# Row block 0 of the second sweep moved into turn 7, second sweep in visits with three banks, later merges, first units reordered

**Profiler page.** One profiled execution on the slowest core, in us unless ns is written; L12 is line 12 of the kernel. 1 busy time (PEld: TensorE's weight loads), 2 busy tenths in 40 slices (PEclk: granted clock), 3 DMA queues, 4 the chain that ended last, 5 costly groups with the idle time before them and its releaser, 6 DMA issues.

```text
span 630.7 us, 7427 instructions
## 1 busy us (share of the span) xinstructions
PE 605.3 (96%) x2662; PEld 481.6 (76%) x2662; DVE 473.7 (75%) x748; ACT 284.1 (45%) x380; POOL 4.7 (1%) x13
## 2 busy tenths in 40 slices
PE   6999989999999999999999999999999999999982
PEld 4887778778867887788778868887788878887861
DVE  5999779768857975785568555766489577899984
ACT  5654434534252244223522262225233474687873
POOL 0000000000000000000000000000000000000000
PEclk8999999999999999999999999999999999999997
DMA  8966744643533454334424433344355656899940
GB/s 310 367 224 213 226 137 145 200 142 114 183 136 114 135 168 133 134 125 142 133 102 133 134 133 116 119 134 135 100 167 169 216 171 236 293 342 341 391 177 33
DMA packets 32853, 112.30 MB, mean 178 GB/s; under 512 B 3952, under 2 KB 4592, under 8 KB 32816
## 3 DMA queue, kind: packets, MB, share of 16 engines
q1 hardware_dynamic: 31968, 109.73, 51.5%
q0 software_dynamic: 560, 1.84, 0.7%
q10 hardware_dynamic: 288, 0.26, 0.2%
HBM read 109.71 MB, written 2.10 MB: 177 GB/s over the span
## 4 chain that ended last, share of the span: by engine, by line
PE 87%; DVE 7%; ACT 3%; issue 2%; DMA 1%; SPq 0%; ACTq 0%; DVEq 0%
PE sum L634 21%; PE sum L636 20%; PE sum L635 20%; PE mlp L649 7%; PE ah L634 5%; PE ah L636 5%; PE ah L635 5%; PE mix L658 2%; DVE x_lo L412 2%; DVE a_lo L412 1%; ACT a_hi L288 1%; PE mix L641 1%; DVE rowacc L429 1%; DMA part<-x 1%; PE sum L715 1%
## 5 line engine op out<-in xcount | busy, mean ns | idle before, releaser
L288 ACT ACTIVATE a_hi<-raw 128x1024 fp32r<-128x1024 f32 x151 | 158.1, 1057 | 263.3 <-PE ah L636 148.6
L412 DVE TENSOR_TENSOR a_lo<-raw,a_hi 128x1024 fp32r<-128x1024 f32 x151 | 183.8, 1222 | 120.1 <-ACT a_hi L288 119.5
L634 PE MATMUL sum<-a_hi,x_hi 128*128 128x512 f32 x512 | 211.1, 412 | 3.6 <-DVE a_lo L412 3.6
L636 PE MATMUL sum<-a_hi,x_lo 128*128 128x512 f32 x512 | 200.7, 392 | 0.0
L635 PE MATMUL sum<-a_lo,x_hi 128*128 128x512 f32 x512 | 200.4, 391 | 0.0
L429 DVE TENSOR_TENSOR rowacc<-rowacc,raw 128x1024 f32<-128x1024 f32 x120 | 146.2, 1218 | 0.1
L634 PEld LDWEIGHTS sum<-a_hi,x_hi 128*128 128x128 f32 x512 | 96.9, 189 | 29.2 <-issue 9.1
L635 PEld LDWEIGHTS sum<-a_lo,x_hi 128*128 128x128 f32 x512 | 97.0, 189 | 24.2 <-issue 5.0
L636 PEld LDWEIGHTS sum<-a_hi,x_lo 128*128 128x128 f32 x512 | 96.8, 189 | 21.1
L412 DVE TENSOR_TENSOR x_lo<-raw,x_hi 128x1024 fp32r<-128x1024 f32 x48 | 57.3, 1218 | 12.8 <-ACT x_hi L288 12.7
L288 ACT ACTIVATE x_hi<-raw 128x1024 fp32r<-128x1024 f32 x48 | 47.8, 1056 | 8.1 <-PE ah L636 7.1
(11 more groups left out here) (73 smaller groups left out, 419.3 us busy)
## 6 DMA issues: line engine op xcount, KB each, us to landing
raw<-adj SPq DMA_DIRECT2D x199, 512.0 KB, 3.4
res<-x SPq DMA_DIRECT2D x7, 256.0 KB, 7.5
part<-x SPq DMA_DIRECT2D x7, 256.0 KB, 7.7
out<-res POOLq DMA_DIRECT2D x7, 256.0 KB, 5.3
wts<-weights SPq DMA_DIRECT2D x1, 576.0 KB, 4.8
raw<-adj SPq DMA_DIRECT2D x2, 256.0 KB, 3.6
out<-res SPq DMA_DIRECT2D x1, 256.0 KB, 2.0
res<-x ACTq DMA_DIRECT2D x1, 128.0 KB, 3.4
```

The source lines that it names most:

```text
L288: nc.scalar.activation(hi[:, c], slot(n), ACT.Copy).then_inc(s_hi, 1)
L412: nc.vector.tensor_tensor(lo[:, c], slot(n), hi[:, c].bitcast(F32), ALU.subtract).then_inc(s_lo, 1)
L634: nc.tensor.matmul(acc[:, :], w_hi[:, wc], hi[:, ac], start=first, stop=False)
L636: return nc.tensor.matmul(acc[:, :], w_lo[:, wc], hi[:, ac], start=False, stop=last)
```

**Timings so far.**

| what | value |
|---|---|
| median of 3 runs | 633.71 us (632.84 to 633.77) |
| the profiled execution's own time | 632.56 us |
| its span | 630.7 us |
| PE busy | 605.3 us (96%) |
| DVE busy | 473.7 us (75%) |
| ACT busy | 284.1 us (45%) |
| PE busy in 0 to 10, 10 to 20, 20 to 40 us | 7.59, 7.42, 20.00 us |
| granted TensorE clock in 10 to 20 us, and in 20 to 40 us | 0.66, 1.00 |
| PE busy in 560 to 600, 600 to 610, 610 to 620, 620 to 631 us | 39.48, 8.84, 7.67, 1.16 us |
| DVE busy in 20 to 40, 560 to 600, 600 to 610 us | 20.00, 39.20, 9.74 us |
| from start to start of the sweeps' matmuls, full clock | 0.23 us |
| the same from 13.1 to 18.3 us | 0.43 us |
| last matmul of the second sweep ends | 619.7 us |

**Reference program.**

```python
def _cxin_conv(x, a, eps, W, b):
    ax = a @ x
    h = ax + (1.0 + eps[0]) * ax
    for i in range(L):                      # L = 3
        h = relu(h @ W[i].T + b[i])
    return h
# first layer: both branches use the same adj
out1, out2 = _cxin_conv(x, adj, eps1, W1, b1), _cxin_conv(x2, adj, eps2, W2, b2)
x = layernorm(x + concatenate((out1, out2), axis=1) @ Wm.T + bm)
# second layer
d_inv_sqrt = sum(adj, axis=1) ** (-0.5)
x = layernorm(x + relu((d_inv_sqrt[:, None] * adj * d_inv_sqrt[None, :]) @ x @ W))
```

**Patch.** Fourteen of the sixteen units of row block 0 of the second sweep are multiplied in turn 7: one after each unit from the fifth on, and two more at its end. They accumulate in the bank `sum00`. The remaining 58 units go in visits to parts of row blocks, with three banks; each bank waits for the aggregate of the row block that had it before. Row blocks now end in the order 0, 1, 7, 2, 3, 5, 6, 4, and row block 4 still has the last eight units. Row block 1 in the `ah` bank comes first in the second sweep. Lags of the endings are set anew. In the first sweep the merge goes from half-unit 11 to 14, and the steps on DVE and ACT behind it one unit later. In turn 0 the split of adjacency unit 1 precedes those of the second x block (`x_high(2)`, `x_low(2)`).

```diff
-ROWS2 = [0, 7, 1, 6, 2, 5, 3, 4]
-UNITS2 = [(p, i, b, u) for p, i in enumerate(ROWS2) for b in range(i, NB) for u in range(UPC)]
+EXTRA = {v: [(0, (v - 4) // UPC, v % UPC)] for v in range(4, UPB)}
+EXTRA[UPB - 1] += [(0, 6, 0), (0, 6, 1)]
+VISITS2 = [(1, range(1, 7)), (2, range(2, 4)), (0, range(7, 8)), (2, range(4, 7)), (1, range(7, 8)), (3, range(3, 5)),
+           (7, range(7, 8)), (3, range(5, 6)), (2, range(7, 8)), (3, range(6, 8)), (5, range(5, 8)), (6, range(6, 8)),
+           (4, range(4, 8))]
+UNITS2 = [(i, b, u) for i, blocks in VISITS2 for b in blocks for u in range(UPC)]
...
+ROWS2 = sorted(range(NB), key=lambda i: LAST_OF[i])
+LAST = [LAST_OF[i] for i in ROWS2]
+AH2 = {0: 0, 1: 1, 2: 2, 3: 0, 7: 1, 5: 1, 6: 0, 4: 2}
...
-LAGS = [(4, 4, 9, 11, 12, 13, 16, 17, 18, 22)] * 2 + [(4, 4, 8, 10, 11, 12, 14, 15, 16, 18)] * 3 + \
-    [(4, 4, 7, 8, 9, 10, 12, 13, 14, 16), (4, 4, 6, 7, 7, 8, 8, 8, 8, 9), (1, 1, 3, 5, 6, 7, 8, 9, 10, 11)]
+LAGS = [(4, 4, 8, 10, 11, 12, 14, 15, 16, 18)] * 5 + \
+    [(4, 4, 7, 8, 9, 10, 11, 12, 12, 13), (4, 4, 6, 7, 7, 8, 8, 8, 8, 9), (1, 1, 3, 5, 6, 7, 8, 9, 10, 11)]
...
+PHASE_A = [("turn", k) for k in range(N7)]
+for v in range(UPB):
+    PHASE_A += [("turn", N7 + v)] + [("extra", x) for x in EXTRA.get(v, [])]
...
-        ah2_bank = [sum_bank[0][0], ah_bank]
+        ah2_bank = [sum_bank[0][0], ah_bank, sum_bank[1][0]]
...
                     if g == 0:
-                        if v + 2 < 2 * NB:
+                        if v == 1:
+                            x_high(2)
+                        if 0 < v < 2 * NB - 2:
                             x_high(v + 2)
...
-                    if v == 11:
+                    if v == 12:
                         square_root((g - 1) * 2 + 1)
+                    if g == NB - 1:
+                        for x in EXTRA.get(v, []):
+                            high1(x)
...
-                    if g == 0 and v + 2 < 2 * NB:
+                    if g == 0 and v == 1:
+                        x_low(2)
+                    if g == 0 and 0 < v < 2 * NB - 2:
                         x_low(v + 2)
...
-                    if v == 10:
+                    if v == 11:
                         h_add(g - 1)
                         statistics(rows(g - 1), s_ln, (g - 1) * LN_STEPS)
-                    if v == 11:
+                    if v == 12:
                         moments(s_ln, (g - 1) * LN_STEPS)
-                    if v == 12:
+                    if v == 13:
                         invert(rstd[0][:, :], (g - 1) * 2 + 1)
                         newton(rstd[0][:, :], s_ln, (g - 1) * 2 + 1)
                         h_normalise(g - 1)
-                    if v == 13:
                         h_high(g - 1)
                         h_low(g - 1)
...
+            def extra(x):
+                i, b, u = x
+                if x == EXTRA[4][0]:
+                    pe.wait_ge(s_hid, (NB - 2) * HID_STEPS + 2)
+                pe.wait_ge(s_h, b + 1)
+                pe.wait_ge(s_lo, split_count(AT[x]))
+                for half in range(UT):
+                    mm = product(ah2_bank[AH2[i]], hs_hi, hs_lo, b * JT + u * UT + half, split(IN_A[x]), half,
+                                 x == EXTRA[4][0] and half == 0, False)
+                mm.then_inc(s_used, 1)
...
-                        if h == 11:
+                        if h == 14:
                             merge(g - 1)
+                    if g == NB - 1:
+                        for x in EXTRA.get(v, []):
+                            extra(x)
...
-                if m == FIRST[p]:
-                    if p == 0:
-                        pe.wait_ge(s_hid, (NB - 2) * HID_STEPS + 2)
-                    if p == 1:
+                if m == FIRST_OF[i] and i > 0:
+                    if i == 1:
                         pe.wait_ge(s_part, NB - 1)
-                    if p >= 2:
-                        pe.wait_ge(s_agg, p - 1)
+                    elif i == 2:
+                        pe.wait_ge(s_hid, (NB - 1) * HID_STEPS + 2)
+                    else:
+                        pe.wait_ge(s_agg, ROWS2.index(BEFORE2[i]) + 1)
```

More of the change, by code:

```diff
@@ L30 @@
 TURN = [[(b, u) for b in [*range(g, NB), *range(g)] for u in range(UPC)] for g in range(NB)]
-ROWS2 = [0, 7, 1, 6, 2, 5, 3, 4]
-UNITS2 = [(p, i, b, u) for p, i in enumerate(ROWS2) for b in range(i, NB) for u in range(UPC)]
-N2 = len(UNITS2)
-FIRST = [min(m for m, x in enumerate(UNITS2) if x[0] == p) for p in range(NB)]
-LAST = [max(m for m, x in enumerate(UNITS2) if x[0] == p) for p in range(NB)]
+EXTRA = {v: [(0, (v - 4) // UPC, v % UPC)] for v in range(4, UPB)}
[4 more added lines that the diff above has]
+UNITS2 = [(i, b, u) for i, blocks in VISITS2 for b in blocks for u in range(UPC)]
+N2 = len(UNITS2)
+BLOCKS2 = sorted({(i, b) for i, b, u in UNITS2} | {(i, b) for x in EXTRA.values() for i, b, u in x})
+assert BLOCKS2 == [(i, b) for i in range(NB) for b in range(i, NB)]
+FIRST_OF = {i: min(m for m, x in enumerate(UNITS2) if x[0] == i) for i in range(NB)}
+LAST_OF = {i: max(m for m, x in enumerate(UNITS2) if x[0] == i) for i in range(NB)}
+ROWS2 = sorted(range(NB), key=lambda i: LAST_OF[i])
+LAST = [LAST_OF[i] for i in ROWS2]
+AH2 = {0: 0, 1: 1, 2: 2, 3: 0, 7: 1, 5: 1, 6: 0, 4: 2}
+BEFORE2 = {i: max((j for j in ROWS2[:ROWS2.index(i)] if AH2[j] == AH2[i]), key=ROWS2.index, default=None)
+           for i in ROWS2}
+assert all(j is None or LAST_OF[j] < FIRST_OF[i] for i, j in BEFORE2.items())
 STEP_NAMES = ("aggregate", "out", "relu", "add", "stats", "moments", "sqrt", "root", "rstd", "norm")
-LAGS = [(4, 4, 9, 11, 12, 13, 16, 17, 18, 22)] * 2 + [(4, 4, 8, 10, 11, 12, 14, 15, 16, 18)] * 3 + \
-    [(4, 4, 7, 8, 9, 10, 12, 13, 14, 16), (4, 4, 6, 7, 7, 8, 8, 8, 8, 9), (1, 1, 3, 5, 6, 7, 8, 9, 10, 11)]
+LAGS = [(4, 4, 8, 10, 11, 12, 14, 15, 16, 18)] * 5 + \
+    [(4, 4, 7, 8, 9, 10, 11, 12, 12, 13), (4, 4, 6, 7, 7, 8, 8, 8, 8, 9), (1, 1, 3, 5, 6, 7, 8, 9, 10, 11)]
 STEP_AT = [{name: LAST[p] + lag for name, lag in zip(STEP_NAMES, LAGS[p])} for p in range(NB)]
@@ L46 @@
 assert all(STEP_AT[p]["norm"] <= STEP_AT[p + 1]["norm"] for p in range(NB - 1))
+N7 = (NB - 1) * UPB
+PHASE_A = [("turn", k) for k in range(N7)]
+for v in range(UPB):
+    PHASE_A += [("turn", N7 + v)] + [("extra", x) for x in EXTRA.get(v, [])]
+NA = len(PHASE_A)
+IN_A = {k: q for q, (kind, k) in enumerate(PHASE_A)}
 SPLIT2 = [(pair, br) for pair in range(PAIRS - 1) for br in range(2)] + \
-    [(None, s) for s in range(SPLIT_SLOTS)] + [(PAIRS - 1, br) for br in range(2)]
+    [(None, (NA + s) % SPLIT_SLOTS) for s in range(SPLIT_SLOTS)] + [(PAIRS - 1, br) for br in range(2)]
 SPLIT2_SLOTS = len(SPLIT2)
-POS7 = {b: [x[0] for x in TURN[NB - 1]].index(b) for b in range(NB)}
-FREED_BY = [max(POS7[2 * pair], POS7[2 * pair + 1]) + UPC - 1 if pair is not None
-            else UPB - SPLIT_SLOTS + s for pair, s in SPLIT2]
+LAST_X = {b: IN_A[N7 + TURN[NB - 1].index((b, UPC - 1))] for b in range(NB)}
+FREED_BY = [max(LAST_X[2 * pair], LAST_X[2 * pair + 1]) if pair is not None
+            else NA - SPLIT_SLOTS + (s - NA) % SPLIT_SLOTS for pair, s in SPLIT2]
 PRE = 6
[L59 to L63, removed]
+PRE_AFTER = {q: [m for m in range(PRE) if min(FREED_BY[m] + SPLIT_SLOTS, NA - 1) == q] for q in range(NA)}
+STREAM = []
+for q in range(NA):
+    STREAM += [PHASE_A[q]] + [("sweep2", m) for m in PRE_AFTER[q]]
 STREAM += [("sweep2", m) for m in range(PRE, N2)]
-AT1 = {k: n for n, (kind, k) in enumerate(STREAM) if kind == "turn"}
+AT = {k: n for n, (kind, k) in enumerate(STREAM) if kind != "sweep2"}
 AT2 = {k: n for n, (kind, k) in enumerate(STREAM) if kind == "sweep2"}
@@ L186, in split2 @@
             return x_hi[s], x_lo[s], slice(pair * UNIT, (pair + 1) * UNIT)
-        def free1(k):
-            return k - SPLIT_SLOTS + 1
         def free2(m):
             if m < SPLIT2_SLOTS:
-                return N7 + FREED_BY[m] + 1
-            return N1 + m - SPLIT2_SLOTS + 1
+                return FREED_BY[m] + 1
+            return NA + m - SPLIT2_SLOTS + 1
         def loads(n):
@@ L234, in _ @@
                 else:
-                    p, i, b, u = UNITS2[k]
+                    i, b, u = UNITS2[k] if kind == "sweep2" else k
                     source = i * UPB + b * UPC + u
@@ L290, in high1 @@
             def high1(k):
-                high(AT1[k], free1(k), split(k))
+                high(AT[k], IN_A[k] - SPLIT_SLOTS + 1, split(IN_A[k]))
             def high2(m):
@@ L296, in sums_out @@
             def sums_out(m):
-                act.wait_ge(s_used, (m + 1) * UPB)
+                act.wait_ge(s_used, IN_A[(m + 1) * UPB - 1] + 1)
                 for br in range(2):
@@ L328, in _ @@
                         high1(k)
-                    if g == NB - 1:
-                        for m in PRE_AFTER[v]:
-                            high2(m)
+                    for m in PRE_AFTER[IN_A[k]]:
+                        high2(m)
                     if g == 0:
-                        if v + 2 < 2 * NB:
```

(57 more changed lines are left out.)

**Effect.** Run time stayed within half a per cent, down by 0.44%.

The changed kernel takes 630.46 us (median of 6 runs, 628.95 to 631.43), the kernel before, run beside it, 632.88 us (632.31 to 633.77). The ratio is 0.9956, 95% interval 0.9942 to 0.997: faster by 0.44%, 2.8 us of 632.9; the two medians lie 2.4 us apart. The forecast was 628.0 us.

A forecast was written before the change was run, and what follows sets the result against it. TensorE was taken to bound the kernel, busy 605 of 631 us. The terms summed as 633.7 - 6.5 - 3 + 1.5 + 1.6 + 1 = 628.3 us; predicted 628.0 us, from 623.0 to 632.0.

The forecast's parts named there:

- Merges: First sweep: five merges wait 6.8 us for DVE's degree value; three half-units more ahead of the merge take away 6.5 us.
- Start: Turn 0: unit 1 split first gives 2 us less wait and part of the half-clock stretch's 2.5 us; 3 us less.
- Waits for DVE's low parts: Second sweep: endings stand 4 to 8 units apart, DVE falls behind, waits of 3.1 us become about 4.5; 1.5 us more.
- two normalisations that meet at the end: End of the second sweep: two normalisations meet ahead of the last relu; 1 us more.
- The saved bank: Start of row block 1: it needs the saved `ah` bank at once, behind ACT's split and copies; new wait of 1.6 us.
- Moving fourteen units into turn 7, where DVE has room, relieves it: Turn 7: DVE has room for fourteen second-sweep units, which relieves it; no term in the sum.

**Why the prediction was right in direction and about twice too large.**

**The main cause.** TensorE's matmuls are the same, and the time moves by its idle time and its clock. The first sweep's parts (merge three half-units later, unit 1 ahead of the second x block) alone gave 622.1 us, 10.7 less than before. The second sweep's part (fourteen units moved into turn 7, the rest in visits with three banks) alone gave 641.9 us, 9.2 more. Together they measured 2.4 us less in the medians, 2.8 by the ratio. So the change is faster in spite of its largest part. In the traces the first sweep wins 11.1 us and 7.6 are given back from turn 7 on: about 3.6 by two waits in turn 7, 1.7 by a wait for the saved bank, 1.2 by waits for low parts and 0.9 at the end. Each wait is counted with some 0.25 us of refilling, which is what a wait of TensorE costs beyond the idle time in its row. Of this, 3.5 us went when turn 7's relus and degree value stood one unit earlier (626.9 us), 2.7 more when ACT also copied turn 7's sums and saved the bank ahead of two splits (624.2 us), and 2.1 us are left against the first sweep's parts alone.

**Merges, forecast -6.5 us (three half-units more ahead of the merge take away five waits for DVE's degree value): right, a little small in the traces.** The five waits of 6.8 us vanished, and turns 1 to 5 became 7.5 us shorter. Four of them won 1.37 us each for a wait of 1.10, so refilling is 0.27 us. Turn 1 won 2.05 for a wait of 2.36, since a new wait of 0.44 us for a low part came at 99 us. With the later merge alone the kernel took 622.5 us, 10.1 less than before; the trace has 7.4 of that in the merges and 3.3 in turn 0, whose code was as before.

**Start, forecast -3 us (unit 1 split first: 2 us less wait, and a part of the half-clock stretch behind it): right in the traces, where turn 0 ends 3.6 us earlier.** The wait shrank from 3.6 to 1.5 us, and the product behind it started 2.0 us earlier. The half-clock stretch did not come: from 13 to 18 us twelve matmuls had started 0.43 us apart, then 0.23, which is worth 2.4 us. A second wait of 0.55 us at 17 us, for a low part of DVE, took some of it back. In the medians the new start alone won 2.8 us (629.8 us), but only 0.5 where the merge was already later (622.1 beside 622.5 us). There the profiled execution kept the full clock with the old start too. How often each order of the start meets the lower clock is not settled by runs as few as these. The Trainium skill, in TensorE: Matmul & The Clock Gate, section "Wait — 56ns, not 53.3ns?", gives 426.7 ns from start to start for 512 columns at the lower clock; the trace agrees, with 0.43 us.

**Waits for DVE's low parts, forecast +1.5 us, and two normalisations that meet at the end, +1 us: right in size, the second with another cause.** The waits for low parts from 525 us on sum to 4.4 us instead of 3.7, seven of them instead of five, which with refilling is some 1.2 us. (The forecast started from 3.1 us, one row of two.) The last aggregate is 0.9 us later behind the last product than before. The forecast put this ahead of the last relu; the trace has it on DVE, where the root sequences of row blocks 5 and 6 stand ahead of the aggregate, which starts 0.9 us behind the last product:

```profile
616.06 0.16 DVE L656 SCALAR_TENSOR_TENSOR shift<-meanvar,rstd 128x4 f32<-128x4 f32 x1
616.17 0.69 DVE L605 TENSOR_TENSOR hid<-sum,part 128x512 f32<-128x512 f32 x1
```

With the two waits of turn 7 and the one for the saved bank removed, the new second sweep still cost 2.1 us, near the 2.5 of these two terms.

**The saved bank, forecast +1.6 us (row block 1 waits until ACT has copied turn 7's sums and saved the `ah` bank): right in the trace, small in the median.** The wait was 1.49 us, some 1.7 with refilling; taking it away won 2.7 us. The clock can make the difference: in one trace it was granted at 0.59 and 0.56 for 4 us right behind this wait, which lost 1.7 us. How many executions had that is not shown.

**The step that failed: "Moving fourteen units into turn 7, where DVE has room, relieves it".** DVE had room in busy time, but room was not what counted. Each extra unit takes one of four slots, so the split of a later turn unit waits until TensorE has done at least one turn unit more, and a small step that stands behind this split in the program comes later too. The relu of layer 1 was run behind such a split, for which ACT had idled 4.8 us, and came 1.8 us late for the layer that needs it. The degree value stood on DVE behind a wait of 1.95 us for a split and then 8.6 us of unbroken work, and came 1.3 us late for the merge, even three half-units later. With both steps one unit earlier in turn 7 the waits were gone, and the stretch from turn 6's sums to turn 7's took 88.3 us instead of 91.9.

The forecast put this term at nothing; it was 3.5 us. That 628.0 us came within 2.5 of the measured 630.46 owes something to luck: the missing 3.5 us was partly offset by 1.0 and 0.6 us by which merges and start were undervalued. The sum also began at 633.7 us, where the kernel before measured 632.9 beside the changed one. From 632.9, the forecast's terms (-5.4), the missing 3.5 and the undervalued 1.6 give 629.4 us; the measured median is 1.1 us more, and the changed kernel's fastest run, the profiled one, 0.4 us less. What the other executions lost is not known.

**What to carry to other kernels.**

Extra work put into a stage with idle engines also takes buffer slots, and every small step behind a slot-bound one moves by the time of the work that must free the slot: before counting free busy time, check how far each small step still runs ahead of the instruction of the busiest engine that needs it. When a change has several parts, time each alone: here the fastest kernel was the change without its largest part (622.1 us). Price a wait of the pacing engine at its row plus refilling (some 0.25 us here), and look at the clock behind it.

**What the runs showed of the hardware.**

Waits of TensorE of 1.5 to 3.6 us were followed in some traces by about 3 to 6 us at the lower clock (1.2 GHz instead of 2.4), and two of these waits, of 1.5 and 2.4 us, in the trace of another kernel not at all. The wait of 1.5 us for the saved bank has a clock of 0.59 and 0.56 behind it in one trace and of 1.00 in another; the wait of 2.4 us for turn 1's degree value 0.74 and 0.50 in one and 1.00 in another. The low stretch behind the wait for the saved bank cost 1.7 us, and the one behind the first wait of the kernel before 2.4 us. The run times spread widely with the wait for the bank kept and turn 7's waits removed (625.35 to 630.18 us, six runs) and little with the bank's wait removed too (623.58 to 624.45 us, four runs). But fewer waits did not always mean a smaller spread: the changed kernel, with all of them, went from 628.95 to 631.43 us.

The Trainium skill, in TensorE: Matmul & The Clock Gate, section "A second HAM failure mode: psum-queue depth-cycling", tells of a bf16 kernel whose frequent short idle times between groups of matmuls make the clock swing between its levels; the waits here are single, and one trace has the lower level, 0.56, behind one of 1.49 us, another 1.00. The same page of the Trainium skill, in "Back-to-back issue gap", states about 131 ns per matmul of 512 columns in a stream with weight loads; here they start 0.23 us apart in the steady stretches, and the measurement decides.
